# The routing stage of a mixture-of-experts kernel, made one tile ahead, with the first expert's inputs prepared in its last turn

### Which function is being tuned?

```python
x = x + tanh(g_xattn) * selective_scan_layer(ctx, layernorm(x))      # stages 1 and 2
# x: 4096 tokens x 1024; E=32 experts, K=4 chosen, G=4 groups, TG=2 kept, CAP=256 rows per expert
n = layernorm(x)
scores = sigmoid(n @ gate_w.T);  sc = scores + gate_bias             # logits, 32 per token
group_scores = top_k(sc by group, 2).sum();  keep the TG best groups
topk_idx = top_k(sc where kept, K);  w = scores[topk_idx] / sum * 2
pos = running count of each expert's tokens (in token order);  dropped where pos >= CAP
out = sum_k w * expert_e(n)        # silu(n@w1) * (n@w3) @ w2, e = topk_idx
shared = (silu(n @ shared_gate) * (n @ shared_up)) @ shared_down     # width 1024
x = x + tanh(g_ffn) * (out + shared)
```

### What was edited?

The logits of tile t+1 move to the end of TensorE's turn t, their tanh on ScalarE to the end of its turn, and the positions of tile t in between the transposes of t-1 and the up product. On VectorE a turn now begins with `choose(t)`, then `h_rest(t-1)`, `norm(t+1)` and `queue(t)` in the same turn. In the last turn, the sync engine loads the ids of the first two experts, GpSimd gathers expert 0's rows, and the first two weight matrices of expert 0 are split; `ids`, `xg` and three of the four weight slots therefore are allocated outside of the stages.

```diff
 # TensorE, pair(j), tile t
                     up(psG, 0, par, s_g)
-                    if route:
-                        ...
-                        after(pe, s_posr, t)
-                        for k in range(KH):
-                            mm = pe.matmul(psR[:, 0:NE], xTf[:, par, k, :], gw[:, k, :], start=(k == 0), stop=(k == KH - 1))
-                        mm.then_inc(s_lg, 1)
                     if route and first:
+                        pe.wait_ge(s_c, 16 * NCONST)
+                        pe.wait_ge(s_init, 1)
+                        logits(t, par)
                         pe.wait_ge(s_wlo, 4)
                     if not first:
                         h_transpose(t - 1)
+                    if route and not first:
+                        positions(t, first)
                     after(pe, s_h, t)
                     up(psU, 1, par, s_u)
                     if route and not last:
                         x_transpose(t + 1, 1 - par)
                     if route and first:
+                        positions(t, first)
                         pe.wait_ge(s_wlo, 6)
                     if not first:
                         down(t - 1)
-                    if route:
-                        pe.wait_ge(s_mask, t + 1)
-                        if not first:
-                            pe.wait_ge(s_run, t)
-                        pe.matmul(psR[:, NE:2 * NE], tri[:], mask[:], start=True, stop=False)
-                        pe.matmul(psR[:, NE:2 * NE], ones[:], run[:], start=False, stop=True).then_inc(s_pos, 1)
+                    if route and not last:
+                        pe.wait_ge(s_xhi, 4 * t + 8)
+                        pe.wait_ge(s_posr, t + 1)
+                        logits(t + 1, 1 - par)
 # ScalarE
-                    if route:
-                        act.wait_ge(s_lg, t + 1)
-                        ...
+                    if route and first:
+                        logit_tanh(t, first)
                     if not first:
                         h_head(t - 1)
 ...
                     if route and not last:
                         x_head(t + 1, 1 - par, j + par)
+                        logit_tanh(t + 1, False)
+                    if route and last:
+                        expert_head(0)
 # VectorE
-                    if route and not last:
+                    if route and first:
                         norm(t + 1, j + par, 1 - par)
-                    if route and not first:
-                        queue(t - 1, j - (par == 0), 1 - par)
+                    if route:
+                        choose(t)
                     if not first:
                         h_rest(t - 1)
+                    if route and not first and not last:
+                        norm(t + 1, j + par, 1 - par)
                     if route:
-                        choose(t)
+                        queue(t, j, par)
                     if route and not last:
                         x_rest(t + 1, 1 - par)
                     multiply(t)
 ...
             if route:
-                queue(TT - 1, TT // 2 - 1, 1)
+                expert_rest(0)
             ...
             h_rest(TT - 1)
+            if route:
+                expert_rest(1)
 # sync engine, after the last turn
+            def first_ids():
+                for scattered in s_sct:
+                    sp.wait_ge(scattered, 16 * TOPK * TT // 2)
+                tab = dr["tab"].rearrange("(s p) o -> s p o", p=P)
+                for r in range(2 * TPE):
+                    sp.dma_start(ids[:, r:r + 1], tab[r]).then_inc(early["ids"][r], 16)
             store(TT - 2, 0)
+            if route:
+                first_ids()
             store(TT - 1, 1)
 # GpSimd, after the last turn
+                for stored in s_xnst:
+                    pool.wait_ge(stored, 16 * TT // 2)
+                for t in range(TPE):
+                    pool.wait_ge(early["ids"][t], 16)
+                    pool.sem_inc(s_carry, 1)
+                    pool.indirect_dma_start(xg[:, t, :], None, dr["xn"], ...).then_inc(early["gat"][t], 16)
 # new helpers of ScalarE and VectorE
+            def expert_head(m):
+                act.wait_ge((s_g, s_u)[m], TT)
+                for half in range(2):
+                    act.wait_ge(early["w4"][m][half], 16)
+                    act.activation(wsp[:, m, 0, halves[half]], raw[:, m, halves[half]], ACT.Copy).then_inc(s_whi, 1)
+            def expert_rest(m):
+                for half in range(2):
+                    dve.wait_ge(s_whi, 2 * (3 + m) + half + 1)
+                    dve.tensor_tensor(wsp[:, m, 1, halves[half]], raw[:, m, halves[half]],
+                                      f32(wsp[:, m, 0, halves[half]]), ALU.subtract).then_inc(s_wlo, 1)
 # experts: the loads of ids, the gather of expert 0 and matrix_head / matrix_rest (0, 0, 0..1) go,
 # with the counts of their semaphores lowered by DONE = 4; the slots of wsp are a list
```

More of the change, by code:

```diff
@@ L1143, in _, with shared_pass @@
                     add_state(k - BEHIND)
-def shared_pass(nc, io, dr, part, slots, weights, ident, arena, early, wsp=None, xT=None, out=None):
+def shared_pass(nc, io, dr, part, slots, weights, ids, xg, ident, arena, early, wsp=None, xT=None, out=None):
     route = part == 0
@@ L1164, in shared_pass @@
         raw = arena[:, 0:2 * WN].rearrange("p (r w) -> p r w", r=2)
-        if route:
-            wsp = sb("wsp", [P, 3, 2, WN], F32R)
         gate = sb("gate", [P, 1])
@@ L1172, in shared_pass @@
         if not route:
-            x1t = sb("x1t", [P, 2, H])
+            x1t = xg
         sg = sb("sg", [P, HB])
@@ L1188, in shared_pass @@
             gw = sb("gw", [P, KH, NE])
-            xTf = sb("xTf", [P, 2, KH, P])
             gate2 = sb("gate_scaled", [P, 1])
@@ L1203, in shared_pass @@
             si = sb("si", [P, 2, TOPK], I32)
+            xTf = sb("xTf", [P, 2, KH, P])
             xin = rest[:, 2 * H:4 * H].rearrange("p (r h) -> p r h", r=2)
@@ L1382, in _ @@
                 turns(pool, TT // 2, pair, last=True)
-                for s in s_sct:
-                    pool.wait_ge(s, 16 * TOPK * TT // 2)
+                for stored in s_xnst:
[3 more added lines that the diff above has]
+                    pool.sem_inc(s_carry, 1)
+                    pool.indirect_dma_start(xg[:, t, :], None, dr["xn"],
+                                            bass.IndirectOffsetOnAxis(ap=ids[:, t:t + 1], axis=0),
+                                            bounds_check=NT - 1, oob_is_err=False).then_inc(early["gat"][t], 16)
         else:
@@ L1440, in down, with logits, positions @@
                             s_d if hb else None)
+            def logits(t, par):
+                for k in range(KH):
+                    mm = pe.matmul(psR[:, 0:NE], xTf[:, par, k, :], gw[:, k, :], start=(k == 0), stop=(k == KH - 1))
+                mm.then_inc(s_lg, 1)
+            def positions(t, first):
+                pe.wait_ge(s_mask, t + 1)
+                if not first:
+                    pe.wait_ge(s_run, t)
+                pe.matmul(psR[:, NE:2 * NE], tri[:], mask[:], start=True, stop=False)
+                pe.matmul(psR[:, NE:2 * NE], ones[:], run[:], start=False, stop=True).then_inc(s_pos, 1)
             def pair(j):
@@ L1456, in pair @@
                     up(psG, 0, par, s_g)
-                    if route:
-                        if first:
-                            pe.wait_ge(s_c, 16 * NCONST)
-                            pe.wait_ge(s_init, 1)
-                        after(pe, s_posr, t)
-                        for k in range(KH):
-                            mm = pe.matmul(psR[:, 0:NE], xTf[:, par, k, :], gw[:, k, :], start=(k == 0), stop=(k == KH - 1))
-                        mm.then_inc(s_lg, 1)
                     if route and first:
+                        pe.wait_ge(s_c, 16 * NCONST)
+                        pe.wait_ge(s_init, 1)
+                        logits(t, par)
                         pe.wait_ge(s_wlo, 4)
@@ L1528, in pair @@
                         scaled_out(t - 2, j - 1, par)
-                    if route:
-                        act.wait_ge(s_lg, t + 1)
-                        if not first:
-                            act.wait_ge(s_ch, (t - 1) * ROUTE + 1)
-                        act.activation(th[:], psR[:, 0:NE], ACT.Tanh, scale=0.5).then_inc(s_th, 1)
+                    if route and first:
+                        logit_tanh(t, first)
                     if not first:
@@ L1543, in pair, with logit_tanh @@
                         x_head(t + 1, 1 - par, j + par)
+                        logit_tanh(t + 1, False)
+                    if route and last:
+                        expert_head(0)
+            def logit_tanh(t, first):
+                act.wait_ge(s_lg, t + 1)
+                if not first:
+                    act.wait_ge(s_ch, (t - 1) * ROUTE + 1)
+                act.activation(th[:], psR[:, 0:NE], ACT.Tanh, scale=0.5).then_inc(s_th, 1)
+            def expert_head(m):
```

(55 more changed lines are left out.)

### What did one profiled run look like?

One profiled execution on the slowest core, in us unless ns is written; L12 is line 12 of the kernel. 1 busy time (PEld: TensorE's weight loads), 2 busy tenths in 40 slices (PEclk: granted clock), 3 DMA queues, 4 the chain that ended last, 5 costly groups with the idle time before them and its releaser, 6 DMA issues. The chain is left out here.

```text
span 4149.8 us, 59457 instructions
## 1 busy us (share of the span) xinstructions
PE 3843.5 (93%) x21088; PEld 3146.5 (76%) x21088; DVE 3046.5 (73%) x3711; ACT 2147.3 (52%) x2256; POOL 1721.3 (41%) x977
## 2 busy tenths in 40 slices
PE   8898588898898898799999989999999999999999
PEld 3444478788788788678888868888888888788887
DVE  7888789999999999877777745555555555455555
ACT  3777689898899898722222234444444444200000
POOL 0233189999999999823333310000000000122222
PEclk9999599999999999899999989999999999999999
DMA  6677843643643643455555646767766666677543
GB/s 234 243 283 251 294 142 105 182 147 104 187 138 109 182 137 118 138 185 177 185 182 184 223 167 235 242 235 241 242 233 235 229 235 232 226 278 264 196 164 117
DMA packets 328294, 819.57 MB, mean 197 GB/s; under 512 B 65920, under 2 KB 109696, under 8 KB 318784
## 3 DMA queue, kind: packets, MB, share of 16 engines
q1 hardware_dynamic: 296240, 750.13, 52.9%
q0 software_dynamic: 31744, 67.23, 5.5%
q10 hardware_dynamic: 144, 0.00, 0.0%
HBM read 603.38 MB, written 245.27 MB: 205 GB/s over the span
## 5 line engine op out<-in xcount | busy, mean ns | idle before, releaser
L1095 POOL TENSOR_TENSOR h<-h,c 128x1024 f32<-128x1024 f32 x512 | 1205.3, 2410 | 38.1 <-DVE h L1078 34.6
L1078 DVE TENSOR_TENSOR_SCAN h<-da,dbu 128x1024 f32<-128x1024 f32 x512 | 1134.8, 2273 | 68.2 <-ACT dbu L1041 39.3
L1048 ACT ACTIVATE da<-dl,ad 128x1024 f32<-128x1024 f32 x512 | 588.4, 1149 | 82.5 <-DVE h L1078 69.3
L1126 PE MATMUL psy<-ident,h 128*128 128x128 f32 x4096 | 562.5, 281 | 44.2 <-POOL h L1095 24.7
L1041 ACT ACTIVATE dbu<-psb 128x1024 f32<-128x1024 f32 x510 | 520.8, 1021 | 72.2 <-PE psb L1116 64.1
L2032 DVE TENSOR_TENSOR wsp<-arena,wsp 128x2048 fp32r<-128x2048 f32 x198 | 447.7, 2289 | 100.4 <-ACT wsp L1984 100.4
L1126 PEld LDWEIGHTS psy<-ident,h 128*128 128x128 f32 x4096 | 447.9, 143 | 77.7 <-POOL h L1095 50.0
L1870 POOL DMA_INDIRECT xg<-scratch_xn,ids x64 | 63.3, 990 | 1032.0 <-PE psT L1888 1010.7
L1984 ACT ACTIVATE wsp<-arena 128x2048 fp32r<-128x2048 f32 x198 | 370.2, 1909 | 23.8 <-DMA arena<-in_w 23.4
L1116 PE MATMUL psb<-m,du_taps 128*128 128x128 f32 x2048 | 288.7, 288 | 63.6 <-ACT dbu L1041 63.4
L1116 PEld LDWEIGHTS psb<-m,du_taps 128*128 128x128 f32 x2048 | 251.5, 193 | 101.1 <-ACT dbu L1041 96.1
(11 more groups left out here) (215 smaller groups left out, 7911.9 us busy)
## 6 DMA issues: line engine op xcount, KB each, us to landing
arena<-in_w SPq DMA_DIRECT2D x192, 1024.0 KB, 6.9
du_taps<-scratch_duT SPq DMA_DIRECT2D x496, 128.0 KB, 2.9
c<-scratch_c SPq DMA_DIRECT2D x64, 512.0 KB, 8.2
scratch_xT<-xT_s SPq DMA_DIRECT2D x32, 1024.0 KB, 4.9
scratch_ob<-ob SPq DMA_DIRECT2D x64, 512.0 KB, 2.6
xT_place<-scratch_xT SPq DMA_DIRECT2D x32, 1024.0 KB, 6.3
scratch_duT<-duT SPq DMA_DIRECT2D x52, 512.0 KB, 4.0
xz<-in_x SPq DMA_DIRECT2D x32, 512.0 KB, 5.6
```

The source lines that it names most:

```text
L1048: act.activation(da[k % 2][:, :], dl[:, i % 2, :], ACT.Exp, scale=ad[:, i % 2, n:n + 1]).then_inc(s_da, 1)
L1078: dve.tensor_tensor_scan(h[:, k % HR, :], da[k % 2][:, :], dbu[:, (k // GN) % 2, k % GN, :], 0.0, ALU.mult, ALU.add).then_inc(s_scan, 1)
L1095: pool.tensor_tensor(h[:, k % HR, :], h[:, k % HR, :], c[:, n, :], ALU.mult).then_inc(s_hc, 1)
L1126: mm = pe.matmul(psy[:, t, :], h[:, k % HR, t * P:(t + 1) * P], ident[:], is_transpose=True, start=(n == 0 and t % 4 == 0), stop=(n == NST ...
```

### What were the times without the change?

| | |
|---|---|
| measured, median of 3 | 4159.72 us (4153.29 to 4159.78) |
| profiled execution, its time / its span | 4151.87 / 4149.8 us |
| PE, DVE, ACT, POOL busy over the span | 93%, 73%, 52%, 41% |
| granted TensorE clock, mean | 0.973 |
| window 1900 to 2000 us (routing): PE, DVE, ACT, POOL busy | 100.00, 78.72, 21.31, 31.32 us |
| waits of PE in 1750 to 2400 us | 12.3 us (L1417), 5.2 us (L1423), 5.3 us (L1483), nearly all in the first turn |
| last psO matmul of part 0 begins / first psG matmul of the experts begins | 2426.70 / 2446.81 us |

### What did the forecast say?

The prediction took TensorE to set the routing stage's pace, with VectorE's work no longer hidden: 4160 + 77 (30 longer turns) - 17 (end of stage) = 4220 us; it forecast 4218 us, range 4160 to 4250.

### Did it help?

The kernel now needs 1.2% more time.

| | before | after |
|---|---|---|
| measured beside each other, median of 4 | 4156.51 us (4144.08 to 4159.78) | 4203.38 us (4200.21 to 4214.84) |
| ratio, 95% interval | | 1.0125 (1.011 to 1.0141) |
| profiled execution, time / span | 4151.87 / 4149.8 us | 4204.32 / 4202.6 us |
| mean granted TensorE clock | 0.973 | 0.975 |

The change makes the kernel 1.25% slower by the ratio; the medians are 46.9 us apart and the two profiled spans 52.8 us. Where they differ is read from the starts of matmuls in the two timelines: of the first x transpose, the last psO matmul of part 0, the first psG and last psO matmul of the experts, and the first psG matmul of part 1.

What follows compares the result with a forecast made beforehand.

Steps and rivals of the forecast that it cites:

- TensorE sets the pace and no matmul goes, so that the looped turns can gain nothing: Routing stage: TensorE's 20.29 us turn has no waits and keeps all its matmuls, so the 30 looped turns gain nothing.
- VectorE's series from the scores to xn delays the transposes of x: Routing turn: choose, h_rest and norm in series start x's transpose at 14.7 us, not 12.1; turn 2.6 us longer, +77 us.
- the add in an idle stretch of VectorE: Case in the routing turn: h_rest's own wait still puts the transpose at 12.8 us; turn 21.0 us, +20 us.
- The hold by GpSimd's add is 2.5 us in every turn: Routing turn: GpSimd's add falls into choose and holds one VectorE instruction for 2.77 us instead of 0.29 us.
- The dearer case of the prediction: Case in the routing turn: GpSimd's add falls into norm and nothing of it overlaps h_rest's wait, +98 us.
- At the end of the stage 17 us come back: End of routing: waits for mask, rows and first weights go, less some 3 us of stage change; about 17 us back.
- the 5.3 us for the mask: End of routing: TensorE's 5.3 us wait for the mask was to go.
- The 4.90 us for the first weight rests: Opening of the expert stage: the 4.90 us wait was to go, as the first splits are ready by then.
- the 10.19 us before the transposes: Opening of the expert stage: the 10.19 us wait was to go, as ids and rows are ready by then.
- The later stages stay as they are: Experts and part 1 after routing: the sum held no term for them, so no change in their time.
- The strongest way to the other side: Routing turn: VectorE finishes before TensorE needs xn, turn stays 20.3 us, only the end's gain remains, 4142 us; chance of faster 0.15.

### Why was the prediction right on the outcome, and which steps missed?

The forecast was slower, 4218 us within 4160 to 4250 us; measured were 4203.38 us. **The main cause of the measured outcome:** once the scores can start only when the logits at the end of a turn are through, TensorE waits in every looped turn for what VectorE makes after them, so that the routing turn takes 21.7 us instead of 20.29 us and the stage 712.6 us instead of 670.6 us. It is shown by leaving that wait out: with the layer norm put ahead of the choice of experts and GpSimd's add cut to 16 columns (most of the residual sum is left out), the turn was 20.33 us and the stage 670.58 us, with all matmuls where the change puts them.

**TensorE sets the pace and no matmul goes, so that the looped turns can gain nothing.** Right. Its turn of 20.29 us had no wait before, and with both waits for VectorE (for xn and for the mask) taken out of the changed kernel it came back to 20.33 us.

**VectorE's series from the scores to xn delays the transposes of x.** Right in mechanism. The scores start 0.51 us into the turn (0.6 forecast), TensorE would come to x's transposes at about 12.2 us (12.1 forecast), and the stretch from there to the next gate product is 8.21 us (8.2 forecast). The prediction also said that with the add in an idle stretch of VectorE the turn would be 21.0 us, since `h_rest` waits for ScalarE then. With the add cut to 16 columns the turn was 21.04 us, and so was the one looped turn of the changed kernel in which the add, whole, came after `choose` and held nothing.

**The hold by GpSimd's add is 2.5 us in every turn.** This is the term that was mis-sized. The add does fall into the choice of experts, as forecast, but late in it: in the turn that was looked at it begins at 2120.60 us, when only one-column operations and one four-column operation are left. Those of one column ran through it at their usual 0.15 to 0.16 us, and only the last, the four-column operation, was held, 1.72 us instead of 0.29 us. So the hold was 1.43 us, xn was done 13.4 us into the turn rather than 14.5 us, the turn grew by 1.4 us rather than 2.6 us, and the stage by 42 us rather than 77 us. I had carried the 2.77 us of one operation over as a constant; it is a matter of which operation meets the add and when. The Trainium skill (Advanced Engine Details and Errata, VectorE Performance Modes) says that VectorE's second port to on-chip memory is shared with GpSimd and that GpSimd's instructions and VectorE's two-port ones block each other. The trace agrees for the four-column operation, held 1.72 us, and shows the reduction, the TENSOR_SCALAR and the RECIPROCAL on one column passing. The dearer case of the prediction, an add that falls into the layer norm and costs all of its time there, +98 us, has the same fault: the norm's statistics ran at their usual 0.68 us under an add, and where a later operation of the norm was held, it took 0.99 us instead of 0.22 us.

**At the end of the stage 17 us come back.** Wrong in size: 8.3 us. The gap between the last down product and the experts' first product went from 20.1 us to 11.8 us. Of the terms, the 5.3 us for the mask did not exist there: that wait is in the first turn, as the table of waits before already said, and it stayed at 4.8 us. The 4.90 us for the first weight rests did go. Of the 10.19 us before the transposes, 7.16 us stayed as a wait for the barrier between the stages, where the prediction left some 3 us. In the kernel before, SyncE issued the next stage's first load 2.9 us after TensorE's last matmul had ended, in the kernel after 7.1 us; and with the norm ahead of the choice and the add cut to 16 columns, TensorE's wait at the same barrier was 4.7 us. So the 7.16 us are not the barrier's own time. What held it is not shown. GpSimd issues the gathers of the rows only at 2465.28 and 2467.21 us, and gathers there land after 5.0 to 7.3 us, so by estimate the last rows came 3.7 to 6.0 us after TensorE's last matmul had ended. The prediction had them ready when the stage opens, 3 us after that matmul.

**The later stages stay as they are.** This was not said but was in the sum, and it was wrong. The experts took 11.4 us more and part 1 8.3 us more, with the same matmuls in the same order. The hoisted `ids` tile moved the weight tile by 32 bytes within 64. A 32 byte spacer ahead of the weight tile, in the kernel before and with nothing else changed, cost 23.6 us (ratio 1.0057) and slowed the 48 matmuls of an expert's gate product from 11.00 to 11.29 us, as the change did (11.27 us); making `ids` 64 bytes wide in the changed kernel brought the experts from 1155.6 us to 1143.3 us and part 1 from 564.4 us to 559.1 us. This is the second cause of the outcome, about 20 us of the 52.8 us by which the profiled spans differ.

That the total came within 15 us is luck in good part, since the errors have opposite signs: 35 us too much for the routing turns, 9 us too much for the gain at the end, 20 us not seen in the later stages.

**The strongest way to the other side** was that VectorE gets through before TensorE needs xn. It did not, in any looped turn: from 1780 to 2400 us TensorE waited for xn 28 times, 33.7 us in all.

### What carries over to other kernels?

When an operation is moved to the end of a turn, add up the whole series of what can start only after it, in the order of the engine that does it, and compare with the time at which the pacing engine needs each result: an engine with 21% of its time free delayed one with none. Moving the layer norm ahead of the choice of experts, with nothing else, only handed the wait to the next result (the mask), and the turn stayed at 21.7 us; both had to be early enough. A hold by another engine's operation cannot be carried over as a constant either: look which operations will lie under it in the new order. And when a change moves an allocation, compare the pace of matmuls that it does not touch, by the distance between their starts and not by the busy share, and look at where the operands' tiles begin.

### What did the runs show of the hardware that was not expected?

The pace of fp32r matmuls of 128 x 512 depends on where their two operands start in on-chip memory. Where the streamed tile (wsp) and the loaded one (xT_place) begin 32 bytes apart within 64, the 48 matmuls of an expert's gate product take 11.27 us (the changed kernel) and 11.29 us (the kernel before with a 32 byte spacer); where they begin alike, 11.00 us (the kernel before, both at 0 modulo 128) and 11.09 us (the changed kernel with `ids` 64 bytes wide, 64 and 0 modulo 128). It is the pair that counts and not the place of the weight tile alone, as the down product shows, whose other operand is hT. Twelve matmuls of psO between two transposes take:

| kernel | wsp and hT, modulo 64 | twelve psO matmuls, us |
|---|---|---|
| before | 0 and 32 | 2.88 |
| before with the spacer | 32 and 0 | 2.87 to 2.89 |
| after | 32 and 32 | 2.84 |
| after with `ids` 64 bytes wide | 0 and 0 | 2.83 to 2.86 |

With the weight tile at 32 in both, the changed kernel has a slow gate product and a fast down product. The routing stage has the pair wsp and xT 32 bytes apart both before and after and runs at the slow pace in both. What makes the part between 11.00 and 11.09 us was not tried, nor why the operands' starts matter to each other at all.

Which VectorE operations GpSimd's tensor add (2.4 us, 128x1024) holds until it ends goes by their kind and inputs and not by their width. A turn of the kernel after in which the add lay under the layer norm, timelines of GpSimd and VectorE:

```profile
1798.39 2.38 POOL L1361 TENSOR_TENSOR arena<-arena 128x1024 f32<-128x1024 f32 x1 [6.10 <-DMA arena<-in_x]
```

```profile
1799.62 0.15 DVE L111 TENSOR_SCALAR rstd_s<-root_s 128x1 int32<-128x1 int32 x1
1799.80 0.99 DVE L113 SCALAR_TENSOR_TENSOR root_s<-rstd_s,root_s 128x1 f32<-128x1 f32 x1
```

A late turn of the changed kernel with `ids` 64 bytes wide, in which the add lay under `choose`:

```profile
2407.39 2.38 POOL L1361 TENSOR_TENSOR arena<-arena 128x1024 f32<-128x1024 f32 x1 [3.29 <-DMA arena<-in_x]
```

```profile
2407.49 0.39 DVE L1694 TENSOR_REDUCE mask_s<-oh_s 128x32 f32<-128x128 f32 x1
2407.81 2.12 DVE L1695 TENSOR_TENSOR ow_s<-oh_s,scores_s 128x128 f32<-128x128 f32 x1
```

Of the operations that began while the add ran, these were held in all cases seen: those with two tensors from on-chip memory as inputs (TENSOR_TENSOR, 2.12 us above instead of 0.28 us; SCALAR_TENSOR_TENSOR, of one column only, 0.99 us instead of 0.22 us) and a TENSOR_SCALAR and a CAST of four columns (1.72 us instead of 0.29 us, 1.68 us instead of 0.17 us). Not held were TENSOR_REDUCE (0.39 us above, reading 128 columns), the statistics of the layer norm (0.68 us, 512 columns), MAX8 (0.19 us), the addition of psH_s, which lies in the accumulators' memory (0.69 us, 512 columns), and the one-column TENSOR_SCALAR and RECIPROCAL (0.15 and 0.16 us). In the kernel before, the held operation starts 0.2 to 0.7 us ahead of the add in the trace, so that the start of the hold is not sharp.
